# Adjacency blocks rewritten in DRAM ahead of the layers that use them, and the order of small work inside an iteration

### Which function is being tuned?

```python
x = _layernorm(x + _L0_gnn_ref(x, adj, ...))     # 1 layer, softmax attention masked by adj
x = _layernorm(x + _L1_gnn_ref(x, adj, ...))     # 12 heads, adj added to the logits
x = _layernorm(x + _L2_gnn_ref(x, adj, ...))     # 2 exponential layers
x = _layernorm(x + _L3_gnn_ref(x, adj, ...))     # 2 layers of L0's kind

def _L2_gnn_ref(h, adj, ...):                    # the exponential layers
    adj_tri = jnp.triu(adj, k=1)
    diag_mask = jnp.triu(adj, k=0) - adj_tri
    for l in range(2):
        m_left = jnp.einsum('bsh,oh->bso', h, W_left[l])
        m_right = jnp.einsum('bsh,oh->bso', h, W_right[l])
        u_left = jnp.einsum('bih,bjh->bij', h, m_left) / temper
        u_right = jnp.einsum('bih,bjh->bij', h, m_right) / temper
        u = u_left * adj_tri + u_left * diag_mask + u_right * jnp.swapaxes(adj_tri, 1, 2)
        delta_exp_u = jnp.exp(u) * adj
        attention = delta_exp_u / (jnp.sum(delta_exp_u, axis=2, keepdims=True) + 1e-10)
        h_lin = jnp.einsum('bsh,oh->bso', h, W_lin[l]) + b_lin[l]
        h = jax.nn.relu(_layer_norm(jnp.matmul(attention, h_lin), ln_a[l], ln_b[l]))
    return h
```

### What was edited?

One new DRAM array holds the adjacency of all graphs with their blocks already in place. Attention writes it, with four transfers from DRAM to DRAM in each iteration; the exponential layers then load a graph's blocks with one transfer of 64 KB instead of four of 16 KB. On VectorE the masked weights `ea` of odd iterations are made before `y` instead of after it; on ScalarE their copy `eT_hi` comes after the third block of `g` in even iterations. The splits of the next stage's weights move from the start to the end of an iteration's part on ScalarE, VectorE (exponential layers) and GpSimd (attention); on ScalarE in attention they move behind `oT_hi` and `turned_hi`.

```diff
+        self.adj_blocks = nc.dram_tensor("adj_blocks", (G, N, N), fp32, kind="Internal").ap()
...
+BLOCKED_FIRST = 8
+
+def place_blocks(core, sp, K, c):
+    early = isinstance(K, int) and 2 * K + c < BLOCKED_FIRST
+    placed = tile_of(core.adj_blocks, K, c).rearrange("(b i) (a j) -> a i b j", b=4, a=4)
+    graph = tile_of(core.adj_in, K, c).rearrange("(a i) (b j) -> a i b j", a=4, b=4)
+    for a in range(4):
+        sp.dma_start(placed[a], graph[a]).then_inc(core.sem("blocked_first" if early else "blocked"), 16)
+
+def blocks_placed(core, sp, K, c):
+    if isinstance(K, int) and K == 0 and c in (0, BLOCKED_FIRST - 4):
+        first = c == 0
+        sp.wait_ge(core.sem("blocked_first" if first else "blocked"), 64 * (BLOCKED_FIRST if first else G - BLOCKED_FIRST))
...
 # exponential layers, sync
-            load_blocks(sp, adjB[:, sl], core.adj_in, K, c + 3, S(f"adjblocks{sl}"))
+            if prev.kind != "e":
+                blocks_placed(core, sp, K, c + 3)
+            sp.dma_start(adjB[:, sl], tile_of(core.adj_blocks, K, c + 3)).then_inc(S(f"adjblocks{sl}"), 16)
...
 # exponential layers, scalar_products
-        core.next_split(act, core.split_hi, n, K, c)
...
+        if c % 2 == 0:
+            g_hi(act, K, c, 2)
         if is_live(K, c - 1):
             act.wait_ge(S("ea"), T("ea", K, c - 1))
             act.activation(eTs[0][:, (c - 1) % 2], ea[:, :], ACT.Copy).then_inc(S("eT_hi"), 1)
-        if c % 2 == 0:
-            g_hi(act, K, c, 2)
         h_hi(act, K, c)
         if c % 2 == 1:
             g_hi(act, K, c + 1, 0)
+        core.next_split(act, core.split_hi, n, K, c)
...
 # exponential layers, vector
     def vector_middle(dve, K, c):
-        if c % 2 == 0:
-            if is_live(K, c):
-                g_lo(dve, K, c, 1)
-            masked(dve, K, c)
+        if c % 2 == 0 and is_live(K, c):
+            g_lo(dve, K, c, 1)
+        masked(dve, K, c)
...
     def vector_late(dve, K, c):
-        if c % 2 == 1:
-            masked(dve, K, c)
-        elif is_live(K, c):
+        if c % 2 == 0 and is_live(K, c):
             g_lo(dve, K, c, 2)
...
 # attention, sync
+        if is_live(K, c):
+            place_blocks(core, sp, K, c)
...
 # attention, gpsimd (the same line moves on ScalarE and, in the exponential layers, on VectorE)
     def gpsimd(pool, K, c):
-        core.next_split(pool, core.split_lo, n, K, c)
...
             pool.tensor_scalar(o[:, (c - 3) % 2], y[:, (c - 3) % 2], col(c - 3, RSTD2), col(c - 3, NMR2),
                                ALU.mult, ALU.add).then_inc(S("o"), 1)
+        core.next_split(pool, core.split_lo, n, K, c)
```

More of the change, by code:

```diff
@@ L431, in load_blocks @@
 def load_blocks(sp, x, dram, K, c, landed):
-    graph = tile_of(dram, K, c)
-    parts = graph.shape[-1] // 128
-    blocks = graph.rearrange("(a i) (k b j) -> b i k a j", a=4, b=4, k=parts)
+    blocks = tile_of(dram, K, c).rearrange("(a i) (k b j) -> b i k a j", a=4, b=4, k=KT)
     for b in range(4):
         rows = slice(32 * b, 32 * (b + 1))
-        sp.dma_start(x[rows].rearrange("p (k a j) -> p k a j", k=parts, a=4), blocks[b]).then_inc(landed, 16)
+        sp.dma_start(x[rows].rearrange("p (k a j) -> p k a j", k=KT, a=4), blocks[b]).then_inc(landed, 16)
+BLOCKED_FIRST = 8
[9 more added lines that the diff above has]
+        sp.wait_ge(core.sem("blocked_first" if first else "blocked"), 64 * (BLOCKED_FIRST if first else G - BLOCKED_FIRST))
 DigcnTiles = namedtuple("DigcnTiles", "xT32 hL hR selfp delta dscr eT eTs z t sm")
@@ L1062, in vector_scores @@
     def vector_scores(dve, K, c):
-        core.next_split(dve, core.split_lo, n, K, c)
         if ph.follows("a", K, c, at=-HEAD_STEPS):
@@ L1145, in vector_turned @@
         if is_live(K, c + 1):
-            dve.wait_ge(S(f"adjblocks{(c + 1) % U}"), B("adjblocks", K, c + 1, U, 64))
+            dve.wait_ge(S(f"adjblocks{(c + 1) % U}"), B("adjblocks", K, c + 1, U, 16))
             dve.wait_ge(S("mask_l"), T("mask_l", K, c - 1))
@@ L1152, in vector_turned @@
             dve.transpose(xT32[:, c % 2].rearrange("p a b -> p (a b)"), x[:, c % U]).then_inc(S("xT32"), 1)
+        core.next_split(dve, core.split_lo, n, K, c)
     ph.programs = Programs(
```

### Where does the old version spend its time?

The page is one execution under the profiler, slowest core; times in us unless marked ns, Lnnn a source line. Parts: engine busy times, 40 slices in busy tenths (PEclk is TensorE's granted clock), DMA queues, the critical chain, the costliest instruction groups (busy, mean ns, idle before and its releaser), DMA issues. The chain is left out here.

```text
span 2909.6 us, 74709 instructions
## 1 busy us (share of the span) xinstructions
PE 2815.5 (97%) x20096; PEld 2663.3 (92%) x20096; DVE 2293.9 (79%) x8607; ACT 1668.6 (57%) x4603; POOL 2095.5 (72%) x3054
## 2 busy tenths in 40 slices
PE   8999998999999999999999999998999999999997
PEld 7999997889999989999998899998999999999997
DVE  6888886889999986776677877777777777888887
ACT  5555555788888884444444555554544444555554
POOL 5877775666776666777777888886766666777776
PEclk9999998999999999999999999999999999999999
DMA  6334342322233224333335444443322223333332
GB/s 157 93 94 95 95 96 66 83 72 69 68 72 72 70 65 97 80 79 78 76 78 127 97 100 100 100 100 96 78 67 66 66 66 78 93 94 94 94 95 71
DMA packets 840087, 250.04 MB, mean 86 GB/s; under 512 B 704906, under 2 KB 837796, under 8 KB 839844
## 3 DMA queue, kind: packets, MB, share of 16 engines
q1 hardware_dynamic: 839972, 248.69, 36.5%
HBM read 172.99 MB, written 75.50 MB: 85 GB/s over the span
## 5 line engine op out<-in xcount | busy, mean ns | idle before, releaser
L420 PE MATMUL bank<-even_hi 128*128 128x384 f32 (+1 forms) x1152 | 421.5, 366 | 16.2 <-POOL even_lo L638 15.2
L422 PE MATMUL bank<-even_hi,even_lo 128*128 128x384 f32 (+1 forms) x1152 | 411.3, 357 | 0.0
L421 PE MATMUL bank<-even_lo,even_hi 128*128 128x384 f32 (+1 forms) x1152 | 411.2, 357 | 0.0
L1355 ACT ACTIVATE e_attn<-a_attn,hs_attn 128x128 f32<-128x128 f32 x768 | 297.4, 393 | 0.6 <-DVE hs_attn L1457 0.6
L1418 POOL TENSOR_TENSOR e_attn<-e_attn,hs_attn 128x384 f32<-128x384 f32 x256 | 204.1, 828 | 120.9 <-DVE hs_attn L1446 120.9
L420 PEld LDWEIGHTS bank<-even_hi 128*128 128x128 f32 x1152 | 217.4, 189 | 40.0 <-issue 15.8
L422 PEld LDWEIGHTS bank<-even_hi,even_lo 128*128 128x128 f32 x1152 | 217.1, 188 | 16.8
L421 PEld LDWEIGHTS bank<-even_lo,even_hi 128*128 128x128 f32 x1152 | 217.6, 189 | 5.5
L420 PE MATMUL bank<-last_hi 128*128 128x384 f32 (+1 forms) x576 | 209.8, 364 | 0.0
L421 PE MATMUL bank<-last_lo,last_hi 128*128 128x384 f32 (+1 forms) x576 | 204.9, 356 | 0.0
L422 PE MATMUL bank<-last_hi,last_lo 128*128 128x384 f32 (+1 forms) x576 | 204.6, 355 | 0.0
(11 more groups left out here) (249 smaller groups left out, 10941.6 us busy)
## 6 DMA issues: line engine op xcount, KB each, us to landing
x<-scratch SPq DMA_DIRECT2D x1280, 48.0 KB, 2.3
scratch<-o SPq DMA_DIRECT2D x192, 192.0 KB, 2.3
res<-scratch SPq DMA_DIRECT2D x192, 192.0 KB, 2.4
adj<-adj SPq DMA_DIRECT2D x384, 64.0 KB, 1.9
scratch<-y SPq DMA_DIRECT2D x128, 192.0 KB, 1.9
x<-x SPq DMA_DIRECT2D x256, 48.0 KB, 2.3
res<-x SPq DMA_DIRECT2D x64, 192.0 KB, 2.4
out<-o SPq DMA_DIRECT2D x64, 192.0 KB, 1.9
```

The costliest lines, as they stand in the source:

```text
L420: pe.matmul(out, lhs[0], rhs[0], start=first, stop=False)
L421: pe.matmul(out, lhs[0], rhs[1], start=False, stop=False)
L422: return pe.matmul(out, lhs[1], rhs[0], start=False, stop=last)
L1355: last = act.activation(e[:, c % 2, i], a[:, i], ACT.Exp, bias=hs[:, c % 2, NM, i:i + 1], accum_out=hs[:, c % 2, ES, i:i + 1])
```

### What were the times without the change?

| | before |
|---|---|
| median of three runs | 2914.23 us |
| the profiled execution's own time | 2911.34 us |
| its span | 2909.6 us |
| TensorE matmuls (PE) busy | 2815.5 us, 97% |
| weight loads (PEld) busy | 2663.3 us, 92% |
| VectorE (DVE) busy | 2293.9 us, 79% |
| GpSimd (POOL) busy | 2095.5 us, 72% |
| ScalarE (ACT) busy | 1668.6 us, 57% |
| DMA packets, bytes | 840087, 250.04 MB |

### What happened to the run time?

Run time went down by 1.8%.

The changed kernel takes 2862.94 us (median of four runs, 2861.34 to 2864.40), against 2913.63 us before (median of four, 2911.36 to 2921.01): a ratio of 0.9823, 95% interval 0.9806 to 0.984. It is faster by 50.7 us, 1.8%. The forecast was 2889 us, between 2873 and 2908: the direction was right, and the gain was twice the forecast one.

The account below looks back on a forecast made before the run. TensorE, busy for 97% of the span, was taken as the bound, so only its idle stretches could give time back: 18 us in the second exponential layer and 7 us from the splits, about 25 us, for 2889 us, between 2873 and 2908.

Parts of the forecast that it names:

- e2: First exponential layer, without residual load or outer normalisation: the prediction's yardstick, TensorE busy 199.28 of 200.00 us, 1460 matmuls; no gain forecast.
- 18 us for the blocks and the order of ea in e3: Second exponential layer: earlier input tiles and an earlier low part of the masked weights return 18 of 26 us.
- the most that e3 can give: Second exponential layer: 137 matmuls in 20 us against 1460 in 200, 6% of an estimated 435 us, or 26 us.
- The splits: Attention's early and late iterations: splits behind the iteration's work end waits for normalised weights, giving back 7 us in all.
- The placing of the blocks in DRAM: Attention: four added issues per iteration take some 2 us; the queue, waiting 4.5 us each, has room for them.
- The feared way to a slower time: Attention: DRAM-internal transfers delay input loads half a microsecond in 64 iterations, 32 us, giving 2921 us; no difference 0.14, slower 0.06.

### Why was the prediction wrong in size?

**The main cause.** At one level of attention the change gives 59 us, where some 25 were forecast: by the traces some 35 us in the second exponential layer (e3), 8 us in the first (e2) and 17 us in attention. In e3's steady iterations two limits lay almost on top of each other, and the change took both away at once. The first was the time in which the one queue issues transfers: 1.94 + 0.38 + 0.35 + 0.36 + 2.91 us and the gaps between them, turn after turn without a recorded wait, 7.02 to 7.42 us and 7.15 us in the mean, which was the steady iteration. The second was the chain over the masked weights, ea. With only the adjacency blocks' load reduced to one issue, the iteration fell to 6.83 us, with ScalarE waiting for ea; with only ea moved ahead of y, the sum with the residual (and ScalarE's copy of it behind a block of g) it stayed at 7.16 us, and VectorE's wait for late input tiles grew from 9.9 to 29.2 us in 200 us; with both it fell to 6.60 us, where TensorE is busy for 200.00 of 200.00 us. That the first limit is the issuing shows in the changed kernel with the same bytes loaded in five issues: e3 went back to 7.19 us and the kernel to 2889.82 us from 2862.94.

**At one level the parts add up like this.** Attention's steady iteration takes 9.33 us in the trace of the kernel before and 9.50 us in all later ones. The kernel before has runs some 10 us apart, and its upper level, 2921.6 us, is taken as that of 9.50 us; no trace of it was kept there. The blocks alone gave 10 us (2911.3, the median of that kernel's six runs at this level), the order of ea alone 14 us (2907.3, two runs), both together 38 us (2883.9): 13 us come only from their being together. The splits of the next stage's weights, moved to the end of the parts, gave 20 us alone (2901.4) and 21 us on top of the other two. The whole gave 59 us. Between the medians it is 50.7 us because three of the four runs before lie at the lower level.

**The term that failed most: 18 us for the blocks and the order of ea in e3, and nothing for e2.** These two measured 38 us together, by the traces 27 in e3 (452.4 to 425.6 us from the first ea to the last) and 9 in e2 (426.3 to 417.4 us). The mechanism was right: the prediction named the full queue and the late low part of ea as what holds e3 back. It put the most that e3 can give at 26 us and then took 18 of it without a reason; the two causes brought all of it. That 26 came so close is in part luck. It compared e3's 137 matmuls in 20 us with e2's 1460 in 200, as if e2 were at TensorE's own pace because TensorE was busy there for 199.28 of 200 us. It was not: after the change e2 issues 1497 matmuls in 200 us, and its iteration went from 6.72 to 6.56 us. By the 150 matmuls in 20 us that e3 issues after the change, the same sum gives 38 us, and with the late splits as well e3 gave 35.

**No gain was forecast in e2**, and the order of ea alone brought all of its steady gain, 6.72 to 6.56 us an iteration. There, too, ScalarE waited for ea, 18.4 us in 200 us before and not at all with the order changed, while TensorE, which had next to no idle time, showed no wait.

**The splits were forecast at 7 us and gave 20.** The prediction priced TensorE's wait for the normalised weights in attention, 5.6 us early and as much again late, and took 7 us of it without a reason. The early wait is gone: TensorE is busy for 70.00 us between 545 and 615 us instead of 63.73. But TensorE's recorded waits were only part of what the iterations lost. Between the traces of two kernels that differ in the splits alone, this wait fell from 13.6 to 5.0 us in all of attention, and attention itself became shorter by 16.6 us. GpSimd, which makes those normalised weights, had stood still for 3.5 us in each of nine iterations, 31.1 us in all, for the high part of a split at the start of its part; that wait is gone. And e3, which also splits weights, gained 7.9 us (425.6 to 417.7 us), which the prediction did not have.

**The placing of the blocks in DRAM, four more transfers in each iteration of attention, was forecast as free, and it is.** Its four issues take 3.15 us instead of the 2 us that were taken for them, and the queue's wait in attention shrank by about that much, from 4.5 to 1.2 us an iteration. Attention's steady iteration is 9.50 us in the profiles of the kernels with the placing, and it is also 9.50 us in those with only ea's order or only the splits changed.

**The feared way to a slower time did not come.** It was that the transfers inside DRAM hold up attention's input loads, for 32 us. No engine shows a wait for a transfer in attention after the change. ScalarE's part of the new order neither costs nor gives anything that can be seen: with the copy of ea back before the third block of g the kernel took 2863.66 us.

**What stays open.** Why attention runs at 9.33 us in one trace and at 9.50 in the others, and changes from one to the other within the trace after the change, was not tried. The kernel before shows both levels, 10 us apart, and so do the kernels with only the blocks or only the order changed, so the change is not the cause of there being two. The changed kernel's four runs lie at one level.

### What carries over to other kernels?

When one queue issues all transfers, add up its issue times in one turn and compare the sum, gaps included, with the iteration: a queue that issues end to end is an engine like any other, and here it limited by its issues, not by their bytes. When two waits are seen in one stage, price each alone and both together: if they are limits and not shares, each alone gives little. The busy share of TensorE hid a lost pace here: e2 showed 199.28 of 200 us at 1460 matmuls, and 200.00 at 1497. So judge whether TensorE is at its pace by its matmuls per microsecond, not by its busy share.

### What did the runs show of the hardware?

The time of an issue hardly followed its bytes. A load of 192 KB held the queue for 0.33 us, one of 64 KB in rows of 512 bytes 0.34 us, five of 512 bytes (four) and 62 KB (one) 1.96 us, four of 16 KB in pieces of 128 bytes 1.94 us, four of 48 KB with a pattern of four dimensions 2.91 us, and four of 16 KB from DRAM to DRAM 3.15 us. Which property of a pattern makes its issue longer was not tried.

The Trainium skill, DMA: Bandwidth & Descriptors, section "Issuing engines are not separate DMA queues", says that the time a sequencer takes to initiate a DMA is usually small relative to the DMA itself. In this case it could not be left out of account: one load of x holds the queue for some 0.73 us (2.91 us for four) and lands a median of 2.3 us after its issue, and the sum of the issues in one queue, 7.15 us a turn with its gaps, set e3's pace. The measurement decides here.

The same page, section "Specifications", gives 512 bytes as the least transfer at line rate. In e3 that had no part in the pace that can be seen: with the blocks read in rows of 512 bytes, in five issues, the iteration was 7.19 us, and with pieces of 128 bytes in four issues, and the same order of ea, 7.16 us.
